# Two pairs of output tiles side by side through a stage's seven Strassen-like products, and another order in the closing pair

## What was changed

The list is written anew. Pairs 0 and 1 of a stage go through the products alternately (1, 2 of pair 0, 1, 2 of pair 1, 5 and 5, 6 and 6, 7 and 7, then 4 and 3); pair 1 has its bank b in the duo `ex`. The tail, logits, gates and expert items stand at other places behind them. In the closing pair of a stage the order 5, 6, 7, 4, 3 becomes 5, 6, 3, 7, 4. The input regions 6, 7, 4, 3 are prepared at the steps (0, 1), (1, 1), (0, 5), (0, 6), behind the weights of the step and no longer ahead of them. The sums of weights get an order of their own (`sum_schedule`). A tile's slot is free when the last product of its pair has been split, whichever that is. The rank tile is ordered later, and the loads of the first tiles stand earlier in their queue.

```diff
 def schedule(stage):
-    at = [("P", 0, 1), ("P", 0, 2)]
-    for p in range(PAIRS[stage]):
-        more = p + 1 < PAIRS[stage]
-        at.append(("P", p, 5))
-        if stage == OUT and p == 1:
-            at.append(("LOGITS", p, 0))
-        if stage == OUT and p == 2:
-            at.append(("EXPERT", p, 0))
-        at.append(("P", p, 6))
-        if stage == GATE and p == 2:
-            at.append(("TAIL", p, 0))
-        if stage == OUT and p == 2:
-            at.append(("EXPERT", p, 1))
-        if more:
-            at.append(("P", p + 1, 1))
-        at += [("P", p, 7), ("L", p, 11)]
-        if more:
-            at.append(("P", p + 1, 2))
-        if stage == OUT and p == 1:
-            at.append(("GATES", p, 0))
-        at += [("L", p, 22), ("P", p, 4), ("L", p, 21), ("P", p, 3), ("L", p, 12)]
-    return at
+    def products(*of):
+        return [("P", p, j) for p, j in of]
+
+    def terms(p, *of):
+        return [("L", p, which) for which in of]
+
+    at = products((0, 1), (0, 2), (1, 1), (1, 2), (0, 5), (1, 5), (0, 6), (1, 6), (0, 7)) + terms(0, 11, 22)
+    at += products((1, 7), (0, 4)) + terms(0, 21) + products((0, 3)) + terms(0, 12)
+    if stage == GATE:
+        at += products((1, 4), (2, 1), (1, 3), (2, 2), (2, 5), (2, 6)) + terms(1, 11, 22, 21, 12)
+        at += products((3, 1)) + [("TAIL", 2, 0)] + products((2, 7), (3, 2)) + terms(2, 11, 22)
+        at += products((2, 4)) + terms(2, 21) + products((2, 3)) + terms(2, 12)
+    else:
+        at += terms(1, 11, 22) + products((1, 4)) + terms(1, 21) + products((2, 1)) + [("LOGITS", 1, 0)]
+        at += products((1, 3)) + terms(1, 12) + products((2, 2), (2, 5)) + [("GATES", 2, 0)] + products((2, 6), (2, 3))
+        at += [("EXPERT", 2, 0)] + products((2, 7)) + [("EXPERT", 2, 1)] + products((2, 4)) + terms(2, 11, 22, 12, 21)
+        at += products((3, 1), (3, 2))
+    last = PAIRS[stage] - 1
+    for p in range(3, last):
+        at += products((p, 5), (p, 6), (p + 1, 1), (p, 7)) + terms(p, 11) + products((p + 1, 2)) + terms(p, 22)
+        at += products((p, 4)) + terms(p, 21) + products((p, 3)) + terms(p, 12)
+    at += products((last, 5), (last, 6), (last, 3), (last, 7)) + terms(last, 11, 22, 12)
+    return at + products((last, 4)) + terms(last, 21)
...
+PREPARE = {(0, 1): 6, (1, 1): 7, (0, 5): 4, (0, 6): 3}
...
+def pair_split(half, stage, p):
+    return max(step_no(half, stage, p, j) for j in range(1, 8)) + 1
...
-        bank_b, bank_d = bc[:, 0, :], cd[:, 1, :]
+        def bank_b(p):
+            return ex[:, 0, :] if p == 1 else bc[:, 0, :]
...
# ScalarE, gate stage (the output stage and VectorE's split_next likewise)
-                        if p == 0 and j in (1, 2, 5, 6):
-                            round_xs(half, GATE, {1: 6, 2: 7, 5: 4, 6: 3}[j])
-                        if (p, j) == (1, 5):
+                        round_next(half, GATE, STEP[GATE][(p, j)])
+                        if (p, j) in PREPARE:
+                            round_xs(half, GATE, PREPARE[(p, j)])
+                        if (p, j) == (1, 3):
                             round_ranks(half)
                             round_lb(half, 0)
-                        elif j == 5 and p == 2:
+                        elif (p, j) == (3, 1):
                             round_lb(half, 1)
-                        elif j == 1 and p == 3:
+                        elif (p, j) == (2, 7):
                             round_lb(half, 2)
...
-                        round_next(half, GATE, STEP[GATE][(p, j)])
```

More of the change, by code:

```diff
@@ new lines, in schedule, with sum_schedule @@
+    last = PAIRS[stage] - 1
[4 more added lines that the diff above has]
+    return at + products((last, 4)) + terms(last, 21)
+def sum_schedule(steps):
+    at, made = [[] for _ in steps], []
+    number = {step: n for n, step in enumerate(steps)}
+    for n in range(len(steps)):
+        for p, j in steps[n + 1:n + 3]:
+            behind = {5: (p - 2, 3), 6: (p, 5), 7: (p, 5), 3: (p, 6)}.get(j)
+            if behind and (p, j) not in made and number.get(behind, -1) <= n:
+                at[n].append((p, j))
+                made.append((p, j))
+    return at, made
@@ L77 @@
              for s, order in enumerate(ORDER))
+SUMS, SUM_ORDER = zip(*(sum_schedule(list(s)) for s in STEP))
+assert all(len(order) == 4 * n for order, n in zip(SUM_ORDER, PAIRS))
 STEPS = len(STEP[GATE]) + len(STEP[OUT])
@@ L139, in lora_no, with sum_no @@
     return LORAS * half + len(LORA[GATE]) * stage + LORA[stage][(p, which)] + 1
+def sum_no(half, stage, p, j):
+    return 4 * pair_no(half, stage, 0) + SUM_ORDER[stage].index((p, j)) + 1
+def pair_split(half, stage, p):
+    return max(step_no(half, stage, p, j) for j in range(1, 8)) + 1
 def pair_no(half, stage, p):
@@ L265, in bank_c @@
             return bc[:, 1, :] if p % 2 == 0 else cd[:, 0, :]
-        bank_b, bank_d = bc[:, 0, :], cd[:, 1, :]
+        def bank_b(p):
+            return ex[:, 0, :] if p == 1 else bc[:, 0, :]
+        bank_d = cd[:, 1, :]
         def bank_of(p, j):
-            return {2: bank_c(p), 5: bank_b, 3: bank_d}.get(j, bank_a(p))
+            return {2: bank_c(p), 5: bank_b(p), 3: bank_d}.get(j, bank_a(p))
         const_in = sem("const_in")
@@ L374, in slot_free @@
             if t < T_GROUP:
-                eng.wait_ge(w_ready, step_no(of, GATE, t // 2, 3) + 1)
+                eng.wait_ge(w_ready, pair_split(of, GATE, t // 2))
             elif t < T_OUT:
@@ L378, in slot_free @@
             else:
-                eng.wait_ge(w_ready, step_no(of, OUT, (t - T_OUT) // 2, 3) + 1)
+                eng.wait_ge(w_ready, pair_split(of, OUT, (t - T_OUT) // 2))
         @block.gpsimd
@@ L448, in _ @@
                     elif (half, q) != LAST_PAIR:
-                        for f, c in ((0, 0), (1, 1), (1, 0), (0, 1)):
+                        for f, c in ((0, 0), (1, 1), (1, 0), (0, 1)) if q + 1 < PAIRS[OUT] else ((0, 0), (1, 1), (0, 1), (1, 0)):
                             store_out(half, q, f, c)
@@ L496, in _ @@
                 load_x(0, 0, k)
-            of = load_ranks(0)
+            load(0, 2, w_gu[0])
             for k in range(KH):
                 load_x(0, 1, k)
+            of = load_ranks(0)
             for k in range(KH, KT):
                 load_x(0, 1, k)
+            load(0, 3, w_gu[1])
             for half in range(HALVES):
-                load(half, 2, w_gu[0])
-                load(half, 3, w_gu[1])
                 load_lb(half, 0)
@@ L509, in _ @@
                         load(half, 2 * p + 3, w_gu[2 * p + 1])
-                    load_lb(half, p)
+                    if p == 2:
+                        load_lb(half, 1)
+                    if p > 1:
+                        load_lb(half, p)
                     if p == 6:
@@ L573, in _ @@
                     g = pair_no(half, OUT, q)
-                    for f, c in ((0, 0), (1, 1), (1, 0), (0, 1)):
+                    for f, c in ((0, 0), (1, 1), (0, 1), (1, 0)):
                         sp.wait_ge({(0, 0): c_read, (1, 1): b_read, (1, 0): a_read, (0, 1): d_read}[f, c], g + 1)
@@ L583, in _ @@
                         load_x(half + 1, c, KH)
+                    load(half + 1, 2, w_gu[0])
+                    load(half + 1, 3, w_gu[1])
                     of = load_ranks(half + 1)
@@ L595, in bank_free @@
                 if st == OUT and p < 2 and j in (1, 2, 5, 3):
-                    duo = {1: 3, 2: (0, 1)[p], 5: 0, 3: 1}[j]
+                    duo = {1: 3, 2: (0, 1)[p], 5: (0, 2)[p], 3: 1}[j]
                     pe.wait_ge(evicted, ITEMS * half + max(i for i in range(ITEMS) if i % 4 == duo) + 1)
@@ L601, in bank_free @@
                     pe.wait_ge(c_read, g - 1 if p != 0 else g)
+                elif j == 5 and p == 1:
+                    if st == GATE and half:
+                        pe.wait_ge(expert_read, 2 * half)
                 elif j == 5 and g:
-                    pe.wait_ge(b_read, g)
+                    pe.wait_ge(b_read, g - 1 if p == 2 else g)
                 elif j == 3 and g:
@@ L637, in rank_term @@
                     pe.wait_ge(v_read, pair_no(half, GATE, p) + 1)
-                bank = {11: bank_c(p), 22: bank_b, 21: bank_a(p), 12: bank_d}[which]
+                bank = {11: bank_c(p), 22: bank_b(p), 21: bank_a(p), 12: bank_d}[which]
                 nc.tensor.matmul(bank, lbw[0:96, f * 2 * P + c * P:f * 2 * P + (c + 1) * P], ranks[0:96, 2 * c + f, :],
@@ L647, in expert_term @@
                     pe.wait_ge(v_read, pair_no(half, OUT, q) + 1)
-                bank = {11: bank_c(q), 22: bank_b, 21: bank_a(q), 12: bank_d}[which]
+                bank = {11: bank_c(q), 22: bank_b(q), 21: bank_a(q), 12: bank_d}[which]
                 for w, a in PASSES:
@@ L655, in tail_terms @@
                 pe.wait_ge(lb_split, LBS * half + 2)
-                if half:
-                    pe.wait_ge(expert_read, 2 * half)
+                pe.wait_ge(b_read, pair_no(half, GATE, 1) + 1)
                 for c in range(CHUNKS):
```

(97 more changed lines are left out.)

## The program it belongs to

```python
def lora_add(base, inp, A, B):                 # one adapter for each sequence
    t = einsum('bri,bni->bnr', A[0][idx], inp)
    return base + einsum('bor,bnr->bno', B[0][idx], t) * 0.5
gate = lora_add(einsum('bnh,fh->bnf', x, W_gate), x, A_gate, B_gate)    # F = 2752, H = 1024
up   = lora_add(einsum('bnh,fh->bnf', x, W_up), x, A_up, B_up)
act  = silu(gate) * up
x = x + lora_add(einsum('bnf,hf->bnh', act, W_down), act, A_down, B_down)

logits = einsum('btd,ed->bte', x, Wr) + language_bias                   # 8 experts
topw, topi = top_k(logits, 2)
gates = sum(one_hot(topi, 8) * softmax(topw)[..., None], axis=-2)
h = einsum('btd,erd->bter', x, A)
x = x + einsum('btd,od->bto', x, W) + 2.0 * einsum('bter,bte,eor->bto', h, gates, B)
```

## Where the time went without the edit

| | |
|---|---|
| time, median of 3 runs | 1698.08 us (1695.29 to 1699.1) |
| the profiled execution | 1695.95 us, its span 1694.2 us |
| TensorE busy | 1639.1 us, 97% of the span |
| VectorE busy | 1102.5 us, 65% |
| ScalarE busy | 583.3 us, 34% |
| GpSimd busy | 94.4 us, 6% |
| DMA | 175.83 MB, mean 104 GB/s |

### Profiler output for the unedited kernel

One profiled execution on the slowest core, in us unless ns is written; L12 is line 12 of the kernel. 1 busy time (PEld: TensorE's weight loads), 2 busy tenths in 40 slices (PEclk: granted clock), 3 DMA queues, 4 the chain that ended last, 5 costly groups with the idle time before them and its releaser, 6 DMA issues.

```text
span 1694.2 us, 19289 instructions
## 1 busy us (share of the span) xinstructions
PE 1639.1 (97%) x7124; PEld 1336.9 (79%) x7124; DVE 1102.5 (65%) x1530; ACT 583.3 (34%) x956; POOL 94.4 (6%) x144
## 2 busy tenths in 40 slices
PE   4999999999999999989989999999999999999899
PEld 3878888888888888758867888888887888887687
DVE  7665555555576666897496555555556666668864
ACT  5533333333331111243355333333334111112432
POOL 4001000000000000000100000000000000000011
PEclk8999999999999999999999999999999999999999
DMA  5226222222342322225532252222324322333143
GB/s 190 72 90 229 102 85 84 91 84 84 108 150 89 98 87 87 81 100 168 105 92 83 90 183 84 85 90 95 102 86 138 108 90 91 92 89 118 75 113 61
DMA packets 63743, 175.83 MB, mean 104 GB/s; under 512 B 9090, under 2 KB 19586, under 8 KB 63650
## 3 DMA queue, kind: packets, MB, share of 16 engines
q1 hardware_dynamic: 49376, 133.33, 24.5%
q0 software_dynamic: 11968, 32.88, 7.2%
q10 hardware_dynamic: 2306, 8.39, 1.2%
HBM read 135.24 MB, written 42.21 MB: 105 GB/s over the span
## 4 chain that ended last, share of the span: by engine, by line
PE 84%; issue 8%; DVE 4%; ACT 1%; DMA 1%; SPq 1%; POOL 1%; DVEq 0%; ACTq 0%; POOLq 0%
PE chain L625 30%; PE cd L625 12%; PE bc L625 11%; PE cd L741 7%; PE bc L741 7%; PE ex L741 7%; PE chain L741 6%; DVE xv_lo L1100 1%; DVE xr L1106 1%; PE bc L639 1%; PE cd L639 1%; PE bc L707 1%; PE chain L639 1%; POOL out L409 1%; PE ex L707 1%
## 5 line engine op out<-in xcount | busy, mean ns | idle before, releaser
L625 PE MATMUL chain<-xv_hi,wv_hi 128*128 128x512 f32 x864 | 342.5, 396 | 41.9 <-ACT xb L783 29.1
L625 PE MATMUL chain<-xv_lo,wv_hi 128*128 128x512 f32 x864 | 339.3, 393 | 0.0
L625 PE MATMUL chain<-xv_hi,wv_lo 128*128 128x512 f32 x864 | 338.9, 392 | 0.0
L1100 DVE TENSOR_TENSOR wv_lo<-stage,wv_hi 128x512 fp32r<-128x512 f32 x216 | 148.7, 690 | 145.4 <-ACT wv_hi L783 144.1
L625 PEld LDWEIGHTS chain<-xv_hi,wv_hi 128*128 128x128 f32 x864 | 164.1, 190 | 83.5 <-ACT xb L783 33.7
L1100 DVE TENSOR_TENSOR wv_lo<-sums,wv_hi 128x512 fp32r<-128x512 f32 x162 | 112.0, 691 | 154.1 <-ACT wv_hi L783 153.8
L783 ACT ACTIVATE wv_hi<-stage 128x512 fp32r<-128x512 f32 x216 | 134.9, 626 | 205.8 <-PE cd L625 109.8
L783 ACT ACTIVATE xv_hi<-stage 128x1024 fp32r<-128x1024 f32 x88 | 89.0, 1050 | 327.5 <-PE cd L707 80.9
L625 PEld LDWEIGHTS chain<-xv_hi,wv_lo 128*128 128x128 f32 x864 | 163.9, 190 | 35.1
L625 PEld LDWEIGHTS chain<-xv_lo,wv_hi 128*128 128x128 f32 x864 | 164.3, 190 | 33.7
L783 ACT ACTIVATE xb<-chain 128x512 f32<-128x512 f32 x171 | 101.9, 596 | 231.0 <-PE chain L625 229.3
(11 more groups left out here) (155 smaller groups left out, 2534.3 us busy)
## 6 DMA issues: line engine op xcount, KB each, us to landing
stage<-w_gu SPq DMA_DIRECT2D x86, 512.0 KB, 4.4
stage<-w_down SPq DMA_DIRECT2D x44, 512.0 KB, 3.6
act_dram<-xb POOLq DMA_DIRECT2D x84, 256.0 KB, 2.3
stage<-act_dram SPq DMA_DIRECT2D x42, 512.0 KB, 3.6
xb<-lb_dram SPq DMA_DIRECT2D x132, 64.0 KB, 4.4
xr<-x_t SPq DMA_DIRECT2D x32, 256.0 KB, 6.1
xr<-x_t SPq DMA_DIRECT2D x16, 512.0 KB, 10.3
stage<-w_out SPq DMA_DIRECT2D x16, 512.0 KB, 4.3
```

What stands on the lines that cost most here:

```text
L625: mm = nc.tensor.matmul(out_bank, wv[w][:, n % WRING, k * P:(k + 1) * P], x_operand(j, a, k), start=opens and first, stop=last, skip_group ...
L1100: return nc.vector.tensor_tensor(dst, whole, high.bitcast(F32), ALU.subtract)
```

## Timing with the edit

The edit cost 0.54% of the run time.

The changed kernel takes 1707.15 us, median of 5 runs (1704.48 to 1708.34), against 1698.08 for the kernel before (5 runs in this comparison): a ratio of 1.0054, with a 95% interval of 1.0039 to 1.0068. It is slower. The span of the profiled execution grew from 1694.2 to 1706.6 us, by 12.4; the medians differ by 9.1.

A forecast was written before the change was run, and what follows sets the result against it. TensorE bounds the kernel almost everywhere, but waits for VectorE at four stage openings. Of 40 plus 4 us two thirds, 30, come back, less 3 for additions: 27 us, so 1671 us, 8 in 10 between 1656 and 1689.

The forecast's parts named there:

- What bounds the openings: Gate and output stage openings: VectorE needs 4.7 us a region against one product of 2.73; two products give 5.5.
- The gain of the openings: Four 20 us windows with the stage openings: about 40 us lie there, openings keeping a part of their stalls.
- The four closings: Stage ends: waits for an eviction of the chain bank, 29.1 us in all, mostly go, about 1 us each.
- the price of what the change adds, 3 us: Behind the openings: later tail terms and routing with fewer products to hide in, 3 us taken off the gain.
- the tail terms: Tail terms one product behind the low-rank terms that free their weights: some 2 us a half added.
- the routing: Routing, some 5.4 us on VectorE, hides in three products where it had four: 0 to 3 us a half added.
- The clock: Opening windows: mean granted clock 0.76 to 0.86; shortfall times busy time gives, as an estimate, another 8 us.
- The way to the other side: Behind the opening: crowded routing, tail weights and tile loads stall TensorE over 10 us a stage: 1706 us; slower 0.06.

The follow-up runs named there:

- both edits: The changed kernel with the gate stage's items in another order and the expert input's low part made earlier: 1681.18 us, ratio 0.9898 to the kernel before.

## Review

### Why the prediction was wrong

The main cause of the slowdown: behind the openings the new order leaves too little work between an item and the item that needs its outcome, in both halves. In the gate stages this cost 22.9 us, at the first expert terms of the output stages 8.2 us, against 20.2 us that the openings and closings won (idle time, and 0.2 us for each matmul that starts 0.43 us behind the one before and not 0.23, called slow below). With only the gate stage's items put in another order, and the tail's weights made sooner, the kernel took 1689.5 us; with the expert input's low part also made sooner, 1681.2, against 1698.1 before and 1707.2 as changed.

- **What bounds the openings: right in part.** The prediction said that TensorE waits there because one combined input region costs VectorE 4.7 us against one product of 2.73 us, and that two pairs side by side give each region two products, 5.5 us, which nearly covers it. A region still costs 2.35 and 2.36 us after the change, and in four 20 us windows that hold the openings TensorE is busy for 13.8 to 17.0 us where it was for 10.7 to 13.3. But over half of that idle time was released by ScalarE: in the kernel before, 24.8 of the openings' 46.0 us of idle time are four waits, one to an opening, of product 7 of pair 0 for ScalarE's copy of product 6 out of their bank (6.1 to 6.3 us each; 1.5 to 2.5 after the change). In the first output stage after the change that copy stands in ScalarE's list behind the rounding of region 4, which waits for VectorE's sums, and product 7 does not use region 4. No run moved the copy ahead, so how much of these waits is VectorE's price and how much ScalarE's order is not shown.
- **The gain of the openings: overstated.** Two thirds of some 40 us were forecast, nearly 27; idle time and slow matmuls in the openings fell by 17.0, from 54.8 to 37.8 us, all of it idle time. The splits and sums of weights, which the prediction named and gave no price, make a region's turn on VectorE 6.5 to 7.1 us long in the first output stage, more than the two products' 5.5. In each output stage 3.6 of 7.9 us of idle time stayed, and as many slow matmuls (7) as before: a shorter wait had the same slow stretch behind it.
- **The four closings: right.** Forecast about 1 us each, measured 3.2 in all; the waits for an eviction there are gone.
- **The step that failed: the price of what the change adds, 3 us.** The prediction allowed "some 2 us a half" for the tail terms and "0 to 3 us a half" for the routing, and took off "3 for these" in all. Measured were 31.1 us (22.9 in the gate stages, 8.2 at the expert terms).
  - It did not see that pair 1's low-rank terms now stand directly ahead of product 1 of pair 3, which needs the bank that they complete. An addition, a SiLU and a multiplication on two engines lie between, behind other work in VectorE's list: TensorE stood for 3.98 us in each half. With product 7 of pair 2 put between, that wait was 1.2 to 1.3 us.
  - The tail's wait was 2.65 us, close to the 2 forecast, but it comes on top of the first.
  - The routing hid well in its three products: TensorE has no idle time there. The wait of 2.70 us behind it had another source: the low part of the expert input stood on VectorE behind a weight whose ring slot only the preceding product frees. Made ahead of that, the wait was gone and the kernel took 1696.3 us, 9.3 us less by the ratios to the kernel before.
  - The clock was counted as a saving only. In each gate stage 20 matmuls behind the new waits started 0.43 us apart and not 0.23, which is the 1.2 GHz level, 4.0 us a half; the kernel before had none there. All 12 matmuls of product 1 of pair 3 were slow: 5.50 us for a product of 2.73, at a granted clock of 0.50. The Trainium skill, "TensorE: Matmul & The Clock Gate", section "What's actually happening", says that "the default state is throttled, and activity releases the throttle"; the trace agrees, with those 12 slow matmuls behind 3.98 us of standing still.
- **The way to the other side** was named with its time: routing, tail weights and tile loads, crowded behind the opening, return all of the gain, 1706 us. It had been given a chance of 6 in 100, and 1707.2 was measured. The place was right; that the time is so close is luck. Of the three causes named only the tail weights are among the waits found, 5.3 us of idle time; the longest, 8.0 us, comes from pair 1's terms, and the openings won 17.0 us and not 27. The list behind the openings had been costed for VectorE's amount of work and not followed from each item to the one that needs its outcome. VectorE had time to spare over the stretch (it was busy for 8.9 and 8.0 us of 20 in the two windows behind the gate stages' openings), but its work was bunched ahead of the item that waited: 9.5 of the 9.8 us before product 1 of pair 3. The split of the ranks, 3.8 us, stands there; making it sooner was not tried.

That two of the three single edits brought part of their wait back as a longer one is also shown: pair 2's terms, which wait for the next reload of the same weight tile, went from 2.5 us to 4.9 with the tail's weights made sooner, and to 4.1 with the other order. What remains behind the gate stages' openings after both edits, 11.4 against 2.6 us before, was not taken further.

### What to carry to other kernels

When a list of items is re-ordered for several engines, take each adjacent pair of items and write down the chain between them: which engine must evict, what else stands ahead in that engine's own list, and how long the item between them lasts. A product of 2.7 us hides one eviction, not an addition, an activation and a multiplication on two engines: 1.2 to 1.3 us of that wait stayed with such a product between. Price a new wait with the slow matmuls behind it: in the changed kernel waits of 2.5 to 4 us brought 7 to 12 of them, some half as much again in time.

### What the runs showed of the hardware that was not expected

The slow stretch did not shrink with the wait ahead of it. In the first output stage's opening a wait of 6.17 us was followed by 7 slow matmuls before the change, and one of 2.47 us by 7 after it. So a wait that was cut to less than half still cost the same 1.4 us of slow matmuls. It is no fixed price: of 33 waits of 2.0 to 2.7 us in the profiles of the changed kernel and its four variants, 30 were followed by 6 to 10 slow matmuls and three (2.05, 2.35 and 2.69 us) by none, and the wait of 2.69 us at the expert terms had none in one half (with the tail's weights made sooner) where the like wait of 2.70 us in the other half of the same execution had 7.
